# Graph attention and expert routing: relation masks added in PSUM with one maximum over relations, and expert counts kept in PSUM

### What does this kernel compute?

```python
def _L0_gnn_ref(hidden, adj, A_interval, a_rel, t_rel, time_w):
    NEG = -9000000000000000.0
    e_struct = jnp.einsum('bid,bjd,rd->bijr', hidden, hidden, a_rel)
    tenc = jnp.cos(A_interval[..., None] * time_w)
    e_time = jnp.einsum('bijt,rt->bijr', tenc, t_rel)
    e = jax.nn.leaky_relu(e_struct + e_time, negative_slope=0.2)
    idx = jnp.clip(adj - 1, 0, 4)[..., None]
    sel = jnp.take_along_axis(e, idx, axis=-1)[..., 0]
    alpha = jnp.where((adj >= 1) & (adj <= 5), sel, NEG)
    alpha = jax.nn.softmax(alpha, axis=-1)
    return jnp.einsum('bij,bjd->bid', alpha, hidden)

def _L0_ffn_ref(x, Wr, W1s, b1s, W2s, b2s, W1p, b1p, W2p, b2p):
    gelu = lambda t: jax.nn.gelu(t, approximate=False)
    shared = gelu(x @ W1s + b1s) @ W2s + b2s
    rw = jax.nn.softmax(x @ Wr, axis=-1)
    topw, topi = jax.lax.top_k(rw, 2)
    topw = topw / jnp.sum(topw, axis=-1, keepdims=True)
    mask = jnp.sum(jax.nn.one_hot(topi, 8) * topw[..., None], axis=-2)
    h = gelu(jnp.einsum('bsd,edf->bsef', x, W1p) + b1p)
    priv = jnp.einsum('bsef,efd->bsed', h, W2p) + b2p
    return shared + jnp.einsum('bsed,bse->bsd', priv, mask)

x = x + _L0_gnn_ref(_layernorm(x), adj, adj, a_rel, t_rel, time_w)   # x: (128, 64, 128)
x = x + _L0_ffn_ref(_layernorm(x), ...)
```

### Which lines change?

The fill of `sel` on GpSimd and the five predicated copies on VectorE are gone. ScalarE converts the adjacency to 16 bits, VectorE makes of it five masks (0 or NEG, bf16), TensorE adds them to the scores in PSUM, and one VectorE reduction takes the maximum over the relations. The two VectorE operations that counted the experts are gone; TensorE accumulates the counts in the bank of the ranks over all groups. The row numbers for the results come from a table, copied by ScalarE, and `idx8` is compared without a cast. VectorE's order within a step changes, as the diff shows, and so does the place of two chunks of the shared expert's first `up`.

```diff
-        is_rel = sb("is_rel", [P, 2, RELATIONS, TPG * NODES], I32)
+        adj_h = sb("adj_h", [P, 2, TPG * NODES], F16)
+        mask_buf = sb("mask_buf", [P, 2 * FC * GROUP], BF16)
+        masks = mask_buf[:, 0:2 * RELATIONS * GN].rearrange("p (c r n) -> p c r n", c=2, r=RELATIONS)
...
-        router_ps = bank[:, 7, 0:TPG * E].rearrange("p (t e) -> p t e", e=E)
-        rank_ps = bank[:, 7, 64:64 + TPG * E].rearrange("p (t e) -> p t e", e=E)
-        total_ps = bank[:, 7, 128:128 + E]
+        router_ps = bank[:, 2, GN:GN + TPG * E].rearrange("p (t e) -> p t e", e=E)
+        rank_ps = bank[:, 7, 0:TPG * E].rearrange("p (t e) -> p t e", e=E)
+        total_ps = rank_ps[:, 0, :]
...
-            def fill(k, c, i):
-
-                if i is None or i >= 2:
-                    hold(pool, s_lsel, 2 * k + c - 1)
-                nc.gpsimd.memset(sel[:, c, :, :], NEG).then_inc(s_fill, 1)
-
             def scatter(k, c, i):
 
+                hold(pool, s_ids, 2 * k + c + 1)
                 hold(pool, s_pos, 2 * k + c + 1)
...
-                at(fill, k, c, i, 1)
                 at(scatter, k, c, i, -3)
                 deviations(k, c, i)
...
+            def adjacency(k, c, i):
+
+                g = 2 * k + c
+                act.wait_ge(s_adj[c], 16 * (k + 1))
+                if i is None or i >= 2:
+                    act.wait_ge(s_mask, g - 1)
+                nc.scalar.activation(adj_h[:, c, :], adj_sb[:, c, :], ACT.Copy).then_inc(s_adjh, 1)
+
+            def result_places(k, c, i):
+
+                g = 2 * k + c
+                if i is None or i >= 2:
+                    act.wait_ge(s_sent[c], 16 * TPG * TOP * k)
+                nc.scalar.activation(rowbuf[:, c, :, :, D],
+                                     plc[:, bass.ds(TPG * TOP * g, TPG * TOP)].rearrange("p (t k) -> p t k", k=TOP),
+                                     ACT.Copy).then_inc(s_ids, 1)
...
                 at(second_norm, k, c, i, -2)
+                at(result_places, k, c, i, -2)
                 at(first_normT, k, c, i, 1)
                 at(scale_by, k, c, i, 1, range(0, 1))
                 at(scale_by, k, c, i, 1, range(1, 2))
                 at(high_part, k, c, i, -2)
                 at(scale_by, k, c, i, 1, range(2, 3))
+                at(adjacency, k, c, i, 2)
                 at(exponentials, k, c, i, 0)
                 at(scale_by, k, c, i, 1, range(3, 4))
...
-            V.memset(count[:, 0, :], 0.0)
-
-            V.tensor_copy(rowbuf[:, :, :, :, D].bitcast(I32),
-                          plc[:, K_PLACE:K_PLACE + 2 * TPG * TOP].rearrange("p (c t k) -> p c t k", c=2, k=TOP))
+            V.tensor_copy(from_own[:, :], cst[:, C_AFTER:C_AFTER + P])
+            V.tensor_copy(ident_b[:, :], ident)
...
-            def mask(k, c, i, r):
-
-                if r == 0:
-                    dve.wait_ge(s_adj[c], 16 * (k + 1))
-                m = V.tensor_scalar(is_rel[:, c, r, :], adj_sb[:, c, :], float(r + 1), None, ALU.is_equal)
-                if r == RELATIONS - 1:
-                    m.then_inc(s_isrel, 1)
-
-            def pick(k, c, i, r):
-
-                g = 2 * k + c
-                if r == 0:
-                    hold(dve, s_fill, g + 1)
-                if r % 2 == 0:
-                    hold(dve, s_scores, SB * g + r // 2 + 1)
-                if r > 0:
-                    hold(dve, s_picked, RELATIONS * g + r)
-                V.copy_predicated(sel[:, c, :, :].rearrange("p t n -> p (t n)"), is_rel[:, c, r, :],
-                                  bank[:, r // 2, GN * (r % 2):GN * (r % 2 + 1)]).then_inc(s_picked, 1)
+            def mask(k, c, i):
+
+                g = 2 * k + c
+                dve.wait_ge(s_adjh, g + 1)
+                if i is None or i >= 2:
+                    dve.wait_ge(s_scores, SB * (g - 1))
+                for r in range(RELATIONS):
+                    last = V.tensor_scalar(masks[:, c, r, :], adj_h[:, c, :], float(r + 1), NEG, ALU.not_equal, ALU.mult)
+                last.then_inc(s_mask, 1)
+
+            def select(k, c, i):
+
+                g = 2 * k + c
+                hold(dve, s_scores, SB * (g + 1))
+                V.tensor_reduce(sel[:, c, :, :].rearrange("p t n -> p (t n)"),
+                                bank[:, 0:SB, :].rearrange("p q n -> p (q n)")[:, 0:RELATIONS * GN].rearrange("p (r n) -> p n r", n=GN),
+                                AX.X, ALU.max).then_inc(s_sel, 1)
 
             def leaky(k, c, i):
-                g = 2 * k + c
-                dve.wait_ge(s_picked, RELATIONS * (g + 1))
+
+                g = 2 * k + c
+                dve.wait_ge(s_sel, g + 1)
                 V.scalar_tensor_tensor(lsel[:, c, :, :], sel[:, c, :, :], SLOPE, sel[:, c, :, :],
                                        ALU.mult, ALU.max).then_inc(s_lsel, 1)
...
-            def result_places(k, c, i):
-
-                if i is None or i >= 2:
-                    dve.wait_ge(s_sent[c], 16 * TPG * TOP * k)
-                ids = rowbuf[:, c, :, :, D].bitcast(I32)
-                V.tensor_scalar(ids, ids, float(2 * GROUP), None, ALU.add)
...
             def choices(k, c, i, part):
 
                 g = 2 * k + c
-                o = 1 - c
                 if part == 0:
                     dve.wait_ge(s_idx8, g + 1)
-                    V.tensor_copy(idxf[:, :, :], idx8[:, :, 0:TOP]).then_inc(s_idxf, 1)
-                if part == 1:
-                    dve.wait_ge(s_idxf, g + 1)
-                    V.tensor_tensor(onehot[:, c, :, :, :], idxf[:, :, :].unsqueeze(3).to_broadcast([P, TPG, TOP, E]),
+                    V.tensor_tensor(onehot[:, c, :, :, :], idx8[:, :, 0:TOP].unsqueeze(3).to_broadcast([P, TPG, TOP, E]),
                                     cst[:, C_IOTA:C_IOTA + E].unsqueeze(1).unsqueeze(1).to_broadcast([P, TPG, TOP, E]),
                                     ALU.is_equal).then_inc(s_onehot, 1)
-                if part == 2:
+                if part == 1:
                     dve.wait_ge(s_onehot, g + 1)
                     V.tensor_tensor(chosen[:, c, :, :], onehot[:, c, :, 0, :], onehot[:, c, :, 1, :], ALU.add).then_inc(s_chosen, 1)
-                if part == 3:
-                    dve.wait_ge(s_chosen, g + 1)
-                    V.tensor_reduce(count_g[:, :], chosen[:, c, :, :].rearrange("p t e -> p e t"), AX.X, ALU.add).then_inc(s_count_g, 1)
-                if part == 4:
-                    dve.wait_ge(s_count_g, g + 1)
-
-                    V.tensor_tensor(count[:, o, :], count[:, c, :], count_g[:, :], ALU.add).then_inc(s_count, 1)
...
-                at(mask, k, c, i, 1, 0)
-                at(pick, k, c, i, 0, 0)
+                at(mask, k, c, i, 1)
                 at(place_in_region, k, c, i, -3, 0)
-                at(mask, k, c, i, 1, 1)
+                at(shift, k, c, i, -2)
                 at(gates, k, c, i, -3, 2)
-                at(shift, k, c, i, -2)
                 at(place_in_region, k, c, i, -3, 1)
-                at(pick, k, c, i, 0, 1)
+                at(first_norm, k, c, i, 1)
                 at(place_in_region, k, c, i, -3, 2)
-                at(first_norm, k, c, i, 1)
-                at(pick, k, c, i, 0, 2)
-                at(mask, k, c, i, 1, 2)
-                at(pick, k, c, i, 0, 3)
-                at(mask, k, c, i, 1, 3)
-                at(pick, k, c, i, 0, 4)
+                at(select, k, c, i, 0)
                 at(sums, k, c, i, -1)
                 at(leaky, k, c, i, 0)
                 at(maximum, k, c, i, 0)
@@ -917,15 +901,10 @@
                 at(low_part, k, c, i, -2)
                 statistics(k, c, i)
                 at(top_two, k, c, i, -2, 0)
-                at(result_places, k, c, i, -2)
                 at(top_two, k, c, i, -2, 1)
                 at(choices, k, c, i, -2, 0)
-                at(mask, k, c, i, 1, 4)
+                at(gates, k, c, i, -2, 0)
                 at(choices, k, c, i, -2, 1)
-                at(choices, k, c, i, -2, 2)
-                at(gates, k, c, i, -2, 0)
-                at(choices, k, c, i, -2, 3)
-                at(choices, k, c, i, -2, 4)
                 at(gates, k, c, i, -2, 1)
 
             pipeline(dve, body, GROUPS, 1, 3)
...
-                        pe.wait_ge(s_picked, RELATIONS * (g - 1) + rels[-1] + 1)
+                        pe.wait_ge(s_sel, g)
                     for n in range(2 * TPG):
                         half = slice(n % 2 * NODES, (n % 2 + 1) * NODES)
                         out_ps = bank[half, q, 0:w].rearrange("p (r t n) -> p r t n", t=TPG, n=NODES)[:, :, n // 2, :]
                         MM(out_ps, xnT[:, c, n * NODES:(n + 1) * NODES],
                            axT[:, rels[0]:rels[-1] + 1, n * NODES:(n + 1) * NODES], start=(n < 2), stop=False, skip_group_check=True)
                     MM(bank[:, q, 0:w], ones[:, :], time_rows[:, rels[0]:rels[-1] + 1, :].rearrange("p r n -> p (r n)"),
+                       start=False, stop=False, skip_group_check=True)
+                    pe.wait_ge(s_mask, g + 1)
```

(76 more changed lines are left out.)

### What did one profiled run look like?

How to read it: one execution, slowest core, us unless ns; L and a number is a source line. 1 busy time by engine, 2 the same in 40 slices (tenths; PEclk the granted TensorE clock), 3 DMA queues, 4 the chain that set the end, 5 groups by cost and what they waited for, 6 DMA issues and landing times.

```text
span 619.1 us, 17774 instructions
## 1 busy us (share of the span) xinstructions
PE 486.8 (79%) x4413; PEld 365.8 (59%) x4414; DVE 462.7 (75%) x1649; ACT 447.3 (72%) x960; POOL 322.8 (52%) x336
## 2 busy tenths in 40 slices
PE   1476666677665663599879999999999999997993
PEld 0354444555454542267657777777777777784773
DVE  6378888888878875496557777777777777774896
ACT  2375566665556664568579899999999999997881
POOL 4023677777776777683005555555555555555000
PEclk9779677777777775699999999999999999999998
DMA  6511222222222511102113232323222322221998
GB/s 174 162 27 37 76 62 65 68 64 68 69 83 82 149 45 47 36 31 69 35 36 86 69 85 68 85 68 85 68 83 71 84 70 81 73 64 50 273 296 235
DMA packets 76013, 53.92 MB, mean 87 GB/s; under 512 B 15554, under 2 KB 69067, under 8 KB 75988
## 3 DMA queue, kind: packets, MB, share of 16 engines
q1 hardware_dynamic: 67012, 34.57, 21.8%
q0 software_dynamic: 8976, 19.04, 8.8%
HBM read 29.30 MB, written 24.28 MB: 87 GB/s over the span
## 4 chain that ended last, share of the span: by engine, by line
PE 43%; POOL 21%; issue 14%; DVE 9%; DMA 6%; ACT 4%; SPq 2%; DVEq 0%; POOLq 0%; ACTq 0%
POOL expert_rows L457 16%; PE bank L1239 6%; PE bank L1217 5%; PE bank L1241 5%; PE bank L1240 5%; PE bank L1219 5%; PE bank L1218 5%; PE bank L1228 5%; POOL rstd L469 4%; PE bank L1207 3%; DMA w_f<-w 3%; DMA w_f<-expert_results 2%; DVE is_rel L938 1%; DVE acc L1039 1%; POOL var_eps L467 1%
## 5 line engine op out<-in xcount | busy, mean ns | idle before, releaser
L497 POOL DMA_INDIRECT expert_results<-xn,yid x144 | 142.0, 986 | 142.0 <-DVE xn L1026 119.1
L457 POOL DMA_INDIRECT expert_rows<-rowbuf,pos x128 | 134.9, 1054 | 59.7 <-issue 36.2
L619 ACT ACTIVATE axT<-bank,bias_t 128x256 f32<-128x256 f32 x288 | 119.4, 465 | 18.8 <-PE bank L1219 12.8
L1076 PE MATMUL bank<-axT,xnT 128*64 128x128 f32 (+1 forms) x768 | 61.8, 318 | 25.4 <-ACT axT L533 25.4
L1217 PE MATMUL bank<-xth,w_h 128*128 128x256 f16 x288 | 78.6, 273 | 1.2 <-DVE xtl L1015 0.9
L1219 PE MATMUL bank<-xth,w_l 128*128 128x256 f16 x288 | 78.5, 273 | 0.0
L1218 PE MATMUL bank<-xtl,w_h 128*128 128x256 f16 x288 | 78.5, 273 | 0.0
L519 ACT ACTIVATE rowbuf<-acc,shift,rstd 128x256 f32 (+1 forms) x64 | 33.2, 590 | 56.9 <-DVE shift L798 37.3
L1001 DVE SCALAR_TENSOR_TENSOR is_rel<-axT,is_rel 128x512 f16<-128x512 f32 x72 | 50.0, 694 | 32.2 <-ACT is_rel L627 32.2
L1076 PEld LDWEIGHTS bank<-axT,xnT 128*64 128x64 f32 x768 | 49.3, 172 | 39.0 <-issue 19.5
L1001 DVE SCALAR_TENSOR_TENSOR hid_parts<-axT,hid_parts 128x512 f16<-128x512 f32 x72 | 49.9, 692 | 27.1 <-ACT hid_parts L627 27.1
(11 more groups left out here) (180 smaller groups left out, 1385.7 us busy)
## 6 DMA issues: line engine op xcount, KB each, us to landing
xt<-expert_rows SPq DMA_DIRECT2D x72, 130.0 KB, 2.3
w_f<-expert_results SPq DMA_DIRECT2D x16, 512.0 KB, 5.5
acc<-x SPq DMA_DIRECT2D x16, 256.0 KB, 3.0
out<-acc SPq DMA_DIRECT2D x8, 512.0 KB, 3.9
w_f<-w SPq DMA_DIRECT2D x1, 2304.0 KB, 16.4
expert_results<-xn,yid POOLq DMA_INDIRECT x144
adj_sb<-adj SPq DMA_DIRECT2D x16, 128.0 KB, 2.3
expert_rows<-rowbuf,pos POOLq DMA_INDIRECT x128, 2.3
```

Of the source, the lines that this page charges most:

```text
L457: nc.gpsimd.indirect_dma_start(out=rows_dram[:, :], out_offset=bass.IndirectOffsetOnAxis(ap=pos[:, c, t, j:j + 1], axis=0), in_=rowbuf[:, ...
L497: nc.gpsimd.indirect_dma_start(out=results_dram[:, :], out_offset=bass.IndirectOffsetOnAxis(ap=yid[:, c, h:h + 1], axis=0), in_=yt[:, c, h ...
L619: last = nc.scalar.activation(hid[:, f, RB * c:RB * (c + 1)], bank[:, 2 * c + f // 2, RB * (f % 2):RB * (f % 2 + 1)], ACT.Gelu, bias=bias_ ...
L1076: MM(out_ps, xnT[:, c, n * NODES:(n + 1) * NODES], axT[:, rels[0]:rels[-1] + 1, n * NODES:(n + 1) * NODES], start=(n < 2), stop=False, ski ...
```

### What were the times without the change?

| | us |
|---|---|
| median of 3 runs (lowest to highest) | 621.66 (620.68 to 621.92) |
| span of the profiled execution | 619.1 |
| scatter issues of the first and of the last group begin | 64.28, 253.51 |
| scatter issues of two groups in between begin | 119.02, 132.71 |
| PE / DVE / ACT / POOL busy over the span | 486.8 / 462.7 / 447.3 / 322.8 |
| POOL on the chain that ended last | 21% of the span |

### What was predicted before the run?

The prediction took a loop between GpSimd (POOL) and VectorE, not VectorE's total, to bound the kernel between 64 and 254 us. Its terms, 9.2 - 0.3 - 2 = +7 us, gave 628.5 us, range 623 to 633.

### Did it help?

The edit cost 1.9% of the run time.

The changed kernel takes 633.31 us (median; 632.25 to 633.65) against 621.17 us for the kernel before beside it. The ratio is 1.0194, 95% interval 1.0181 to 1.0206: 12.1 us slower. The forecast was 628.5 us, 623 to 633. One figure of the table ahead of the prediction needs mending: 253.51 us is where the scatter of the fifteenth of the sixteen groups begins; the last begins at 266.29 us.

What follows compares the result with a forecast made beforehand.

Steps and rivals of the forecast that it cites:

- this loop: Between 64 and 254 us: POOL computes rstd, VectorE's shift waits for it, POOL's scatter issues wait for pos; 13.7 us a step.
- The fill on GpSimd, which the change removes, pays nothing: In each step on POOL: the removed fill, 0.30 us, lies in the shadow of the wait for pos and gains nothing.
- The work freed on VectorE pays little, and the work added on TensorE costs nothing there: In the loop: VectorE already idles 1.28 us ahead of shift; added matmuls and ScalarE copies fall on engines with slack.
- pos later by 0.77 us in each of 12 steps, 9 us: Steps 3 to 14: first_norm (1.03 us) and the small gate product (0.08) precede pos, the copy (0.34) goes: 9 us lost.
- 2 us won in the first steps from VectorE's smaller load: In the first steps, where VectorE is taken as the busier engine: its smaller load saves an estimated 2 us.
- 0.3 us won in the last steps: In the last steps, which have no first_norm: about 0.3 us won, once.
- Stage two passes the loss on unhidden: In stage two: TensorE is nearly always busy and nothing hides the shift, so the sum of +7 us reaches the total.

### Why the kernel came out 12 us slower, and what the prediction missed

**The cause of the loss is one position in VectorE's order.** GpSimd's next round of scatter issues waits for pos, and the change wrote pos behind the four operations of the first layer norm instead of ahead of them. With pos put back ahead of them and all else of the change kept, the kernel took 621.56 us beside 621.52 for the kernel before. With only that order put into the kernel before, it took 632.14 us. The prediction named this loop and this cause, and both hold.

**What failed is the rest of its sum**, which forecast +7 us. It took 2 us off for the first steps, and it put what follows stage one at nothing. By stretch, forecast and measured:

| stretch | forecast | measured |
|---|---|---|
| start to the first scatter (one later pos, less 2 us) | -1.2 | +0.3 |
| the next 11 steps | +8.5 | +8.0 |
| the last 4 steps | -0.3 | +0.4 |
| from the last scatter to the end | 0 | +3.5 |

**The fill on GpSimd, which the change removes, pays nothing: right.** With the fill kept and only the new order put in, a step of the kernel before takes 14.5 us, and one of the changed kernel, which has no fill, 14.4 us.

**The work freed on VectorE pays little, and the work added on TensorE costs nothing there: right.** VectorE's saving turned into a longer wait for rstd: 3.02 us instead of 1.28, and still 2.08 with pos put back. With every mask matmul done twice the time stayed at 633.3 us. With the order mended, what the freed work gives is 0.19 us a step.

**pos later by 0.77 us in each of 12 steps, 9 us: nearly right.** It measured 0.73 us a step, 8.0 us in 11 steps; the twelfth layer norm stands ahead of the first scatter and counts in the first steps.

**2 us won in the first steps from VectorE's smaller load: this is a term that was mis-sized.** The first scatter begins at 64.60 us instead of 64.28; with pos put back, at 64.00, so only 0.3 us are won. The prediction took VectorE's load for the limit there, but for the first group VectorE was waiting. The single maximum needs the scores of all five relations, and the adjacency now takes a turn on ScalarE ahead of the exponentials. Timelines around the first group, DVE and ACT of the changed kernel, then the same of the kernel before:

```profile
30.20 1.49 DVE L774 TENSOR_REDUCE sel<-bank 128x256 f32<-128x1280 f32 x1 [10.96 <-PE bank L1060]
...
26.28 1.48 ACT L574 ACTIVATE w_h<-w_f 128x1536 f16<-128x1536 f32 x1 [8.29 <-DMA w_f<-w]
...
33.15 0.43 ACT L553 ACTIVATE adj_h<-adj_sb 128x256 f16<-128x256 int32 x1
```

```profile
29.12 0.44 DVE L767 COPY_PREDICATED sel<-is_rel,bank 128x256 f32<-128x256 int32 x1 [6.68 <-PE bank L1078]
...
25.31 1.48 ACT L564 ACTIVATE w_h<-w_f 128x1536 f16<-128x1536 f32 x1 [7.72 <-DMA w_f<-w]
```

Before, four of the five copies were done when the last scores came at 29.12 us, and one of 0.44 us was left. After, the whole maximum of 1.49 us starts at 30.20 us, and the weights land about 1 us later. So the first group's selection ends 2.1 us later than before (31.69 against 29.56 us). The cast of the weights begins at 26.3 to 27.4 us in the four kernels with the change and at 25.3 to 25.8 in the three without it; why stays open. Counted from that cast, the first scatter comes after 38.3 us in the changed kernel and after 40.1 in the kernel before with the same order; with pos ahead of the layer norm it is 36.6 us with the change, and 39.0 and 38.0 in two kernels without it. A gain near the 2 us of the forecast may therefore be there; these are single traces. What the sum lacked is the late start, which takes it back.

**0.3 us won in the last steps: wrong in sign**, they lost 0.4 us. In two of these four steps GpSimd waits 1.49 us for pos instead of 1.41, since the small gate product now stands ahead of it; the rest was not traced.

**Stage two passes the loss on unhidden: right, but the sum had no term of its own for what follows stage one.** There the change loses another 3.5 us. 1.6 of it lie between the last scatter and the first routed gelu. The moved chunks lengthen this drain: counted from the fifteenth group's scatter it is 59.9 to 61.0 us in three kernels without the move, 61.5 to 61.8 in three with it, and 60.5 with the total of the counts put ahead of the two chunks. The other 1.9 us come after the first routed gelu, most of them in the wait for the last load of results. DVE's timeline at the end, before and after:

```profile
612.93 1.22 DVE L1039 TENSOR_TENSOR acc<-acc,w_f 128x1024 f32<-128x1024 f32 x1 [1.36 <-DMA w_f<-expert_results]
```

```profile
625.20 1.22 DVE L1018 TENSOR_TENSOR acc<-acc,w_f 128x1024 f32<-128x1024 f32 x1 [2.75 <-DMA w_f<-expert_results]
```

That is 1.4 of the 1.9 us. This wait was 3.35 and 3.34 us in two other kernels with the change, and 1.50 and 1.56 in two others without it. In one more with the change (the one with the mask matmuls twice) TensorE's last product came later instead, and the wait did not show. From the last sending of results to the end there are 53.2 to 54.4 us in the four kernels with the change and 51.9 to 52.3 in the three without it. What in the change lengthens this end stays open: the wider tables alone made the kernel before 0.8 us slower and left the wait for the last load at 1.56 us.

The Trainium skill, page "Perfetto Trace Analysis", section "Identifying the Most-Contended Engine", says to optimize the engine with the highest occupancy first. Here that was VectorE: busy for 135.82 us of the twelve steps from 64.3 to 228.0 us before, and for 120.11 us of the same steps, 64.6 to 236.2 us, after; and they became longer. Even with pos put back, with VectorE busy for 122.66 us of its twelve steps, eleven of them were only 2.1 us shorter than before. In this stretch the measurement goes against the rule. The page's next section, "Optimization Strategy", says to look at the gaps of the chosen engine and what ends them. That leads into the loop: the gap of VectorE ahead of shift ends with GpSimd's rstd, and the gap of GpSimd, whose occupancy is lower (120.10 us before), ends with pos.

### What carries over to other kernels?

When two engines hand work back and forth, price a change by what stands between the arrival of one's signal and the giving of the other's: one line of order was worth 12 us here, and 13.2 us of work less on the busiest engine in the same steps (135.8 against 122.7, with pos in its old place) 2 us. Put what another engine waits for first, and let the long operation that nobody waits for yet (here the layer norm) follow. Merging several operations that start as their inputs come into one that needs all of them can cost where a pipeline fills: 1.49 us of work were left here when the first group's last scores came, instead of 0.44. Matmuls moved out of an idle stretch turn up on the chain of the next one.

### What did the runs show of the hardware?

The maximum over 1280 PSUM values for each of 128 partitions took 1.48 us, 1.40 us from its start to the next start, where the five predicated copies of 256 had taken 5 x 0.34 = 1.70 us: one pass over the same values is hardly cheaper than five. The Trainium skill, page "VectorE: DVE Perf Modes", section "The perf-mode tier table", has tensor_reduce run at one element a cycle whatever its source; the 1.48 us agree with that (an estimate from that page's 0.96 GHz: 1.33 us and a fixed part).

Five masks of 256 values in 16 bits took 0.77 us together, 0.154 us each, against 0.26 to 0.33 us for each in 32 bits. The conversion to 16 bits costs ScalarE 0.43 us a group beside that.

The last group's four float32 transposes took 1.11 us in the changed kernel and 0.66 us before. Windows of the two kernels at these transposes (the last columns are the granted clock, the DMA share and GB/s), after and before, with the stretch ahead of them:

```profile
263.10:264.20 1.10, 1.10 (x4) 0.71 (x4) 0.00 (x0) 0.05 (x1) 0.21 (x1) 0.50 0.18 61
258.30:263.10 4.80, 0.00 (x1) 0.00 (x1) 0.59 (x4) 2.13 (x5) 3.13 (x4) 0.50 0.08 28
```

```profile
254.46:255.15 0.69, 0.66 (x4) 0.42 (x4) 0.00 (x0) 0.00 (x0) 0.14 (x1) 1.00 0.00 0
248.50:252.50 4.00, 4.00 (x11) 1.47 (x10) 0.55 (x6) 0.17 (x1) 3.19 (x4) 0.52 0.15 50
```

Before, TensorE worked through the shared expert's four chunks from 248.10 to 252.95 us, the clock rose at their end, and after 1.5 us of idle time the transposes ran at 1.00 (2.4 GHz). After, with two of the chunks moved away, it stood idle for 4.8 us ahead and the transposes ran at 0.50 (1.2 GHz). The chunks in place do not assure the high clock, though. In the kernel before with wider tables the clock rose earlier (0.67 on average from 248 to 252 us), the four chunks were done at 252.00 us, TensorE stood idle for 2.26 us, in which the clock fell from 1.00, and the same transposes ran at 0.50 again (timeline of PE, then the window):

```profile
254.26 1.12 PE L1100 MATMUL bank<-cst,rowbuf 128*128 128x128 f32 x4 [2.26 <-ACT rowbuf L519]
```

```profile
254.26:255.38 1.12, 1.12 (x4) 0.72 (x4) 0.00 (x0) 0.00 (x0) 0.14 (x1) 0.50 0.18 59
```

The low clock costs these four transposes 0.45 us. They took 1.11 to 1.12 us in all four kernels with the chunks moved, and 0.66, 0.66 and 1.12 us in the three without. What of the 0.45 us reaches the total was not measured.
